# Scattering weighted rows of a graph network by one fp32 product in place of three bf16 products

**Profiler page.** How to read it: one execution, slowest core, us unless ns; L and a number is a source line. 1 busy time by engine, 2 the same in 40 slices (tenths; PEclk the granted TensorE clock), 3 DMA queues, 4 the chain that set the end, 5 groups by cost and what they waited for, 6 DMA issues and landing times. The chain is left out here.

```text
span 6993.8 us, 108716 instructions
## 1 busy us (share of the span) xinstructions
PE 3427.8 (49%) x33505; PEld 2686.3 (38%) x33640; DVE 3226.7 (46%) x6523; ACT 1340.9 (19%) x3067; POOL 4547.2 (65%) x4437
## 2 busy tenths in 40 slices
PE   0222222599999767754444444233333344444376
PEld 0222221355555466643344333222222333333365
DVE  6100000477777788885666666232344422222244
ACT  0000000122222145533444332000000122222100
POOL 4677777677777445537777772777777477777600
PEclk9999999555555555555555556666656677777788
DMA  5222221344444434423322323222211222222265
GB/s 100 83 81 80 84 79 56 115 129 131 129 125 132 111 123 138 138 78 75 76 74 74 74 74 92 61 52 52 51 48 48 51 74 76 73 74 77 74 161 138
DMA packets 343925, 622.99 MB, mean 89 GB/s; under 512 B 78949, under 2 KB 234503, under 8 KB 323760
## 3 DMA queue, kind: packets, MB, share of 16 engines
q1 hardware_dynamic: 198076, 331.89, 15.0%
q0 software_dynamic: 135616, 233.91, 14.6%
q10 hardware_dynamic: 10164, 56.28, 2.0%
HBM read 398.59 MB, written 225.12 MB: 89 GB/s over the span
## 5 line engine op out<-in xcount | busy, mean ns | idle before, releaser
L462 POOL DMA_INDIRECT ring<-node_rows,idx_ring x1664 | 1693.7, 1018 | 624.7 <-issue 521.5
L462 POOL DMA_INDIRECT ring<-rel_rows,idx_ring x832 | 818.2, 983 | 382.4 <-issue 381.2
L488 POOL DMA_INDIRECT messages<-ring,idx_ring x832 | 826.3, 993 | 326.7 <-issue 325.7
L1570 PE MATMUL PS<-ring,ohf 128*128 128x128 f32 x3328 | 598.9, 346 | 877.0 <-DMA ring<-rel_rows,idx_ring 699.7
L445 POOL DMA_INDIRECT records<-ring,idx_ring x832 | 809.3, 973 | 303.1 <-issue 262.6
L1570 PEld LDWEIGHTS PS<-ring,ohf 128*128 128x128 f32 x3328 | 538.6, 250 | 937.7 <-issue 931.0
L686 DVE TENSOR_REDUCE hbuf<-PS 128x1024 f32 (+1 forms) x416 | 505.4, 1223 | 167.2 <-PE PS L1449 138.3
L1362 PE MATMUL PS<-wea,scaled 128*128 128x8 f32 x832 | 186.0, 362 | 774.0 <-DVE ring L618 774.0
L838 DVE TENSOR_SCALAR ohf<-iota,rec 128x128 f32<-128x128 f32 x832 | 237.2, 366 | 709.9 <-PE PS L1570 700.8
L1449 PE MATMUL PS<-apartT,ohT 48*128 48x128 bf16 x3328 | 503.9, 305 | 55.3 <-issue 54.4
L1362 PEld LDWEIGHTS PS<-wea,scaled 128*128 128x128 f32 x832 | 181.3, 330 | 794.2 <-issue 731.7
(11 more groups left out here) (258 smaller groups left out, 7010.2 us busy)
## 6 DMA issues: line engine op xcount, KB each, us to landing
arena<-hotT_rows SPq DMA_DIRECT2D x156, 512.0 KB, 3.7
edge_rows<-ring SPq DMA_DIRECT2D x52, 1056.0 KB
ring<-edge_rows SPq DMA_DIRECT2D x52, 1056.0 KB, 4.9
messages<-att ACTq DMA_DIRECT2D x52, 1032.0 KB, 8.9
ring<-messages SPq DMA_DIRECT2D x52, 1032.0 KB, 5.7
ring<-node_rows,idx_ring POOLq DMA_INDIRECT x1664
hotT_rows<-arena SPq DMA_DIRECT2D x52, 512.0 KB, 3.0
arena<-in_edge_attr_dram SPq DMA_DIRECT2D x52, 492.0 KB
```

The lines of the kernel that those rows point to most:

```text
L462: pool.indirect_dma_start(out=ring[:, h, t, 0:w], out_offset=None, in_=table, in_offset=bass.IndirectOffsetOnAxis(ap=idx_ring[:, h, t:t + ...
L488: pool.indirect_dma_start(out=messages[:, :], out_offset=bass.IndirectOffsetOnAxis(ap=idx_ring[:, h, t:t + 1], axis=0), in_=ring[:, h, t, ...
L1570: last = pe.matmul(PS[:, bass.ds(blocks[t] * D, D)], ohf[:, q % 2, t, :], ring[:, h, q * GT + t, 0:D], start=False, stop=True, skip_group_ ...
```

**Starting point.**

| quantity | value |
|---|---|
| median of 3 runs | 6991.6 us (6988.52 to 6996.1) |
| the profiled execution's own span | 6993.8 us |
| PE (matmul) busy | 3427.8 us, 49% |
| DVE (VectorE) busy | 3226.7 us, 46% |
| ACT (ScalarE) busy | 1340.9 us, 19% |
| POOL (GpSimd) busy | 4547.2 us, 65% |

**Task.**

```python
# layer 0, per edge: att from source, target and edge terms
ex = jnp.exp(att - m[tgt])                       # m: maximum per target, at least 0
denom = segment_sum(ex, tgt) + (num_edges - deg)[:, None] * jnp.exp(-m)
h_prime = segment_sum((ex / denom[tgt])[:, :, None] * h_src, tgt)
# layer 1
edge_score = jnp.exp(edge_score - jnp.max(edge_score))
neigh_sums = segment_sum(edge_score, tgt_ind)
out_feat = segment_sum(proj_feat[src_ind] * (edge_score / (neigh_sums[tgt_ind] + 1e-16))[..., None], tgt_ind)
# each layer: x = layernorm(x + layer(x)); layers 2 and 3 sum messages per node too
```

**Patch.** In layers 0 and 1 the three bf16 parts go, with the ScalarE copies, the VectorE and GpSimd subtractions and their semaphores. VectorE makes the one-hot in fp32, in four buffers (the halves of `ohf` and `scaled`), and TensorE multiplies it with `vals` itself in fp32: two products per tile instead of six. ScalarE now waits for a group's sums (`acc`) before it writes the next exponentials into the same `vals` buffer.

```diff
-        parts = [a.bitcast(bf16).rearrange("p (k t c) -> p k t c", k=3, c=VW) for a in (...)]
+        hot_f = [a[:, p, :, :] for a in (ohf, scaled) for p in range(2)]
...
-                        pool.tensor_tensor(v, v, parts[q][:, 0, :, 0:D + 2 * H], ALU.subtract).then_inc(sem("rest0"), 1)
...
-                def rest(n, q):
-                    dve.wait_ge(sem(f"part0_{L}"), n + 1)
-                    nc.vector.tensor_tensor(vals[:, q, :, 0:w], vals[:, q, :, 0:w], parts[q][:, 0, :, 0:w], ALU.subtract)
-                def last_part(n, q, early):
-                    dve.wait_ge(sem(f"part1_{L}"), n + 1)
-                    nc.vector.tensor_tensor(parts[q][:, 2, :, 0:w], vals[:, q, :, 0:w], parts[q][:, 1, :, 0:w], ALU.subtract)
+                def hot(n, q, early):
                     if not early:
                         dve.wait_ge(sem(f"acc{L}"), n - 3)
                     nc.vector.tensor_tensor(
-                        hot4(q)..., iota_b[:, :]...,
+                        hot_f[q], iota[:, :].unsqueeze(1).to_broadcast([P, GT, P]),
                         rec[:, bass.ds(n * GT, GT), F_DLOC:F_DLOC + 1].to_broadcast([P, GT, P]), ALU.is_equal)
...
                     # VectorE, layer 0, one group
+                    hot(n, q, start)
                     if not (start and q < 1):
                         scale(n - 1, *before(h, q), i)
-                    if not (start and q < 3):
-                        last_part(n - 3, before(h, q, 3)[1], first and GPH * h + q < 7)
...
-            def part0(L, n, q, early):      # ScalarE: parts[q][:, 0] = vals
-            def part1(L, n, q):             # ScalarE: parts[q][:, 1] = vals, after the subtraction
...
                     if not start:
-                        act.wait_ge(sem("parts_made0"), n - 3)
+                        act.wait_ge(sem("acc0"), n - 3)
                     act.wait_ge(sem("shifted"), n + 1)
                     act.activation(vals[:, q, :, D:D + H], arg_g[:, q % 2, :, :], ACT.Exp)
...
                 def add(n, q):
-                    pe.wait_ge(sem(f"parts_made{L}"), n + 1)
+                    pe.wait_ge(sem(f"hot_made{L}"), n + 1)
+                    pe.wait_ge(sem(f"weighted{L}"), n + 1)
                     blocks = blocks_of(n, blk_dst)
                     for t in range(GT):
-                        hot = hot4(q)[:, t * P:t * P + P]
-                        for k in range(3):
-                            pe.matmul(PS[:, bass.ds(blocks[t] * D, D)], hot, parts[q][:, k, t, 0:D], ...)
-                        for k in range(3):
-                            last = pe.matmul(PS[:, bass.ds(blocks[t] * NS + SUM0, m)], hot, parts[q][:, k, t, D:D + m], ...)
+                        hot = hot_f[q][:, t, :]
+                        pe.matmul(PS[:, bass.ds(blocks[t] * D, D)], hot, vals[:, q, t, 0:D], ...)
+                        last = pe.matmul(PS[:, bass.ds(blocks[t] * NS + SUM0, m)], hot, vals[:, q, t, D:D + m], ...)
                     last.then_inc(sem(f"acc{L}"), 1)
```

More of the change, by code:

```diff
@@ L249, in gnn_resnorm_kernel @@
         vals = arena[:, o:o + GPH * GT * VW].rearrange("p (a t c) -> p a t c", a=GPH, c=VW)
[L250 to L255, removed]
+        assert GPH * GT * VW <= T * H
+        hot_f = [a[:, p, :, :] for a in (ohf, scaled) for p in range(2)]
         tab_T = ohf[:, :, :, :].rearrange("p a t c -> p (a t c)")[:, 0:H * P]
@@ L470, in _ @@
                 gather(L, node_rows[:, :], RW, "scored0" if L == 0 else "weighted1")
[L471 to L476, removed]
-                        pool.tensor_tensor(v, v, parts[q][:, 0, :, 0:D + 2 * H], ALU.subtract).then_inc(sem("rest0"), 1)
-                    ring_steps(pool, rest)
             for j in range(XB):
@@ L738, in maxima @@
                 split(tab_w, [tab_t[:, :, k, :] for k in range(3)])
-                for a in parts:
-                    nc.vector.memset(a[:, 0, :, VW - 1:VW], 1.0)
+                for q in range(GPH):
+                    nc.vector.memset(vals[:, q, :, VW - 1:VW], 1.0)
                 nc.vector.memset(small[:, 11, 2:3], 0.0).then_inc(sem("tab_split"), 1)
@@ L790, in weigh @@
             def weigh(L):
-                w = D + (2 * H if L == 0 else H)
                 def scale(n, h, q, i):
@@ L804, in scale @@
                         vals[:, q, :, D:D + H].unsqueeze(3).to_broadcast([P, GT, H, HD]), ALU.mult).then_inc(sem(f"weighted{L}"), 1)
-                def rest(n, q):
-                    dve.wait_ge(sem(f"part0_{L}"), n + 1)
-                    nc.vector.tensor_tensor(vals[:, q, :, 0:w], vals[:, q, :, 0:w], parts[q][:, 0, :, 0:w], ALU.subtract).then_inc(sem(f"rest{L}"), 1)
-                def last_part(n, q, early):
-                    dve.wait_ge(sem(f"part1_{L}"), n + 1)
-                    nc.vector.tensor_tensor(parts[q][:, 2, :, 0:w], vals[:, q, :, 0:w], parts[q][:, 1, :, 0:w], ALU.subtract)
+                def hot(n, q, early):
                     if not early:
@@ L816, in last_part @@
                     nc.vector.tensor_tensor(
-                        hot4(q).rearrange("p (t c) -> p t c", c=P), iota_b[:, :].unsqueeze(1).to_broadcast([P, GT, P]),
-                        rec[:, bass.ds(n * GT, GT), F_DLOC:F_DLOC + 1].to_broadcast([P, GT, P]), ALU.is_equal).then_inc(sem(f"parts_made{L}"), 1)
+                        hot_f[q], iota[:, :].unsqueeze(1).to_broadcast([P, GT, P]),
+                        rec[:, bass.ds(n * GT, GT), F_DLOC:F_DLOC + 1].to_broadcast([P, GT, P]),
+                        ALU.is_equal).then_inc(sem(f"hot_made{L}"), 1)
                 def body(n, h, q, i, first):
@@ L880, in half_body @@
                         half_scores(m, h, i)
-                        if not start:
-                            rest(n - 1, 3)
                         over_lanes(m)
-                        if not start:
-                            last_part(n - 1, 3, first)
+                        for q in range(2):
+                            hot(n + q, q, start)
                         running_max(m)
@@ L888, in half_body @@
                         scale(n + 1, h, 1, i)
-                        rest(n, 0)
                         if not start:
                             rescale(m)
-                        last_part(n, 0, start)
-                        rest(n + 1, 1)
+                        hot(n + 2, 2, start)
                         scale(n + 2, h, 2, i)
-                        last_part(n + 1, 1, start)
-                        rest(n + 2, 2)
+                        hot(n + 3, 3, start)
                         scale(n + 3, h, 3, i)
-                        last_part(n + 2, 2, start)
                 if L == 2:
@@ L906, in weigh @@
                     loop(dve, RINGS, half_body)
-                    rest(LASTG, GPH - 1)
-                    last_part(LASTG, GPH - 1, False)
                     return
@@ L911, in weigh @@
                 scale(LASTG, 1, GPH - 1, RINGS - 1)
-                for k in range(2, -1, -1):
-                    last_part(LASTG - k, GPH - 1 - k, False)
             def norm(L):
@@ L1204, in gather_loop @@
                     keep(LASTG, 1)
-                else:
-                    part1(1, LASTG, GPH - 1)
-            def part0(L, n, q, early):
[L1210 to L1215, removed]
-            def part1(L, n, q):
-                w = D + (2 * H if L == 0 else H)
-                act.wait_ge(sem(f"rest{L}"), n + 1)
-                act.activation(parts[q][:, 1, :, 0:w], vals[:, q, :, 0:w], ACT.Copy).then_inc(sem(f"part1_{L}"), 1)
             def weigh_half(m, h, start):
                 n = GPH * m
-                if not start:
-                    part1(1, n - 1, GPH - 1)
                 act.wait_ge(sem("max_ready"), m + 1)
@@ L1231, in weigh_half @@
                     if not start:
-                        act.wait_ge(sem("parts_made1"), n + q - 3)
+                        act.wait_ge(sem("acc1"), n + q - 3)
                     act.activation(vals[:, q, :, D:D + H], att_h[:, h, q * GT:q * GT + GT, :], ACT.Exp, bias=small[:, 5, 2:3])\
                         .then_inc(sem("weights_made1"), 1)
-                part0(1, n, 0, start)
-                part0(1, n + 1, 1, start)
-                part1(1, n, 0)
                 if not start:
+                    act.wait_ge(sem("factor_made"), m + 1)
                     act.wait_ge(sem("acc1"), n)
@@ L1241, in weigh_half @@
                         .then_inc(sem("rescaled_a"), 1)
[L1242 to L1245, removed]
             def weights():
@@ L1259, in body @@
                                    ACT.Exp, scale=-1.0).then_inc(sem("weights_made0"), 1)
[L1260 to L1263, removed]
                 ring_steps(act, body)
-                part0(0, LASTG, GPH - 1, False)
-                part1(0, LASTG - 1, GPH - 2)
-                part1(0, LASTG, GPH - 1)
             def std(L):
@@ L1291, in _ @@
             gather_loop(1)
-            act.wait_ge(sem("parts_made1"), T // GT)
+            act.wait_ge(sem("acc1"), T // GT)
```

(17 more changed lines are left out.)

**Forecast.** The prediction took layer 0's weighting to become TensorE-bound and layer 1 to stay bound by GpSimd's gathers. Layer 0's +160 us and layer 1's -30 us on the kernel before led to 7120 us, range 6985 to 7410.

**Outcome.** New time over old: 1.0588, so slower.

| | median | all runs |
|---|---|---|
| before, on the same chip | 6993.85 us | 6988.52 to 6997.04, 4 runs |
| after | 7405.68 us | 7401.23 to 7407.66, 4 runs |

The ratio is 1.0588, 95% interval 1.0573 to 1.0603: the change makes the kernel 412 us slower. The direction was forecast; the size was forecast as +128 us and is more than three times that, close to the upper end of the stated range.

What follows compares the result with a forecast made beforehand.

Steps and rivals of the forecast that it cites:

- TensorE would bind layer 0: Layer 0's weighting: fp32 scatter plus lookups 0.46 plus idle 0.8 us, 3.4 us a group at high clock, 4.9 at low.
- a narrow fp32 product costs what a wide one costs: Layer 0's scatter: eight 8-column records take 1.78 us at the low clock, estimated 1.06 at the high, whole weights being loaded.
- Dense fp32 ran at the high clock in the last stage, so I lean to it: Layer 0's weighting: mostly high clock, part of the stage low, +160 us, between +110 (high) and +420 (low).
- the 980 hoped for: Layer 1, bound by GpSimd: less VectorE traffic may take gathers from 1.04 towards 0.98 us, -30 us.
- VectorE's scaling in layer 0: Layer 0's weighting: scaling 0.7 to 0.96 us within VectorE's about 1.7 us a group, which stops binding.
- The rival on the other side: High clock throughout, small products nearly free, layer 0 at 2.9 us a group, layer 1 gives 30 us: 6960 us; faster 0.15.

**Why the forecast had the direction right and the size wrong.**

**The main cause.** The change replaces 24 bf16 products per group of four tiles by 8 fp32 products, and at the clock that TensorE has in layer 0's weighting stage those 8 take 3.4 us where the 24 took 1.6. TensorE becomes the limit, a group goes from 2.9 to 4.98 us in the middle of the stage, and the stage, 208 groups, becomes 419 us longer, against +412 us for the kernel; with the change kept in layer 1 and undone in layer 0 the kernel took 6979.93 us, 0.9974 of before. Two parts of the 4.98 us were taken away one at a time: without the products of 9 columns (8 and a column of ones for the exponential sums and degrees) a group took 3.49 us and the kernel 7086.3 us; with eight buffers of weighted rows in place of four, so that the exponentials don't wait for the previous scatter, 3.74 us and 7158.05 us. Either cut leaves the kernel slower than before, and the clock at half speed.

**Right: TensorE would bind layer 0, and VectorE, ScalarE and GpSimd work there would be worth nothing.** The forecast took TensorE's work in a group as the fp32 scatter plus 0.46 us of lookups plus 0.8 us of idle time. After the change VectorE is busy 56 us of 200 and TensorE 163, with 0.93 us of pauses a group. The forecast of 4.9 us a group at the low clock, +420 us, was 1.6% under the 4.98 measured.

**Right in the price: a narrow fp32 product costs what a wide one costs (the forecast: as much as its weight load, and not by its columns).** The forecast priced it from 8-column products of the setup at 0.445 us. At the low clock it costs what a product of 128 columns costs: a tile of one wide and one narrow product begins every 0.85 us, and a second wide one makes it 1.28; left out, each narrow product gave back 0.37 us. The profile's clock row reads 1.00 in the setup, but the times there are the low level's: 16 weight loads of 128 fp32 columns in 3.49 us there, one every 0.21 us, against 0.11 us in layer 0 in a run whose clock was 1.00 there. So the price was rightly used for the low clock. At the high clock the forecast estimated 1.06 us for four narrow products; in a short burst at a granted clock of 1.00, with an extra wide product in every tile, the products began every 0.22 us on average, 0.9 us for four. The Trainium skill, page "TensorE: Matmul & The Clock Gate", section "Weight-path perf modes — Fast Weight Load (FWL) and DoubleRow", says that the fast weight load is on with 128 weights and an input that isn't fp32. This case's rows agree with that so far as they go: six bf16 products, each with its own load, took about 0.4 us a tile, two fp32 ones 0.85; no run here told the weight loads apart from the products' own time.

**Wrong, and this is the step that failed: "Dense fp32 ran at the high clock in the last stage, so I lean to it".** The forecast had computed +420 us for the low clock and +110 for the high one and put +160 into the sum, so 260 us of the loss were left out by the choice of the clock. The granted clock in layer 0 was 0.50, of its two levels (1.2 and 2.4 GHz) the low one, for the whole stage. The last stage's scatter has products of 128 columns only; layer 0's has one narrow product for each wide one, and pauses of about 0.9 us in each group. The runs show that taking away either alone was not enough. With eight buffers and all products kept, TensorE busy 200 of 200 us, the clock stayed at 0.50. With the narrow products gone and four buffers it stayed at 0.50. With eight buffers and no narrow products it rose: to a mean of 0.85 where they were left out, and to 1.00 where each was replaced by a wide one, where the kernel took 6900.35 us with the same number of products and nearly twice the columns, 258 us less than with the narrow ones. So an analogy from a stage with another mix of shapes carried the forecast, when the nearer row was that of layer 0 itself, at 0.50 while 73% busy, with the same column counts in bf16. That the direction came out owes nothing to the clock: both of the forecast's levels gave a slower kernel.

The same page of the Trainium skill, section "What's actually happening", puts it that "the default state is throttled, and activity releases the throttle". Here the profile's busy time does not order the clocks: busy 200 of 200 us with narrow products, 0.50; 147 of 200 with wide ones and four buffers, 0.50; 160 of 200 with wide ones and eight buffers, 0.85; and the last stage of the kernel before, busy 45.5 of 60 us (6640 to 6700 us) with wide ones alone, 0.89. If activity is read as this busy time, the measurement differs from that sentence, and the measurement decides. What exactly the clock answers to was not settled by these runs. Pauses as such don't bring it down: they came to 40 of 200 us in the run at 0.85, and to 2.2 us at a time in the last stage, against 37 of 200 us in the changed kernel; whether they keep it from rising is open.

**Slightly off: layer 1.** It stayed bound by GpSimd, as forecast, though TensorE went from 89 to 154 us of 200. The gathers fell from 1044 to 1019 ns, not to the 980 hoped for: 832 times 25 ns is 21 us, and the stage became 18 us shorter (30 forecast). That the relief comes from fewer VectorE operations beside the gathers, 8 subtractions less per half of the ring, is likely but was not tested by itself.

**Not seen in the forecast: VectorE's scaling in layer 0.** The forecast took 0.7 to 0.96 us for it, from a mean over both layers of 0.96. By stage it was 1.22 us in layer 0, where GpSimd subtracts beside it, and 0.68 in layer 1, where it only gathers; after the change it is 0.68 in both. So about 0.5 us of VectorE's 2.55 us a group before was time that went with GpSimd's subtractions. No run took that subtraction away by itself, and the gain was worth nothing here, as TensorE binds.

**The rival on the other side.** A high clock throughout and narrow products that cost nothing would have given 6960 us. With eight buffers and the narrow products left out the kernel took 6827 us, at a clock of 0.85: a kernel with both conditions would be faster than before, but this one has neither. And no row shows a narrow product that costs nothing beside a wide one: in that burst at 1.00 three products, one of them narrow, took 0.67 us.

**What to carry to other kernels.**

Before trading several bf16 products for one in fp32, count products and not columns: here a product of 9 columns against 128 fp32 weights cost as much as one of 128 columns (0.42 us in the stream at the low clock), so each narrow companion doubles the bill. Price TensorE work at the clock that the same stage shows with the same mix of shapes, and give a rise of the clock little weight until a run of that mix shows it. And look at what a dropped intermediate buffer decoupled: with the parts gone, the exponentials waited for the scatter itself, and four more buffers gave 248 us back. Take an operation's mean by stage: one over both layers hid that the scaling took 1.22 us in one and 0.68 in the other.

**What was not expected of the hardware.**

TensorE can be busy 200 of 200 us and be granted 0.50 all the time; with half of the products exchanged from 9 to 128 columns, into a fixed place in PSUM, it was granted 1.00. The fixed place is not needed for a rise: with those products left out it was granted 0.85. More work per group made the stage 1.24 us a group faster.

At the clock of 1.00 a product of 128 fp32 columns began every 0.22 us in the run with eight buffers and wide products only, 0.89 us for four; the last stage's bursts, from which the forecast took 1.13 us for four, last 2.27 us for eight products with the tail of the last one in them.
